# Mixture-of-heads stage: picked query rows fetched by indirect DMA instead of masked copies, both normalisations from one set of moments

## The chip, the core and the metric

The kernel runs on one core of a Trainium2 chip. The metric is the device time of one execution in microseconds (us); the span of a profile is the same thing seen by the hardware profiler. Five engines run their own instruction streams in order: PE (TensorE, matmuls), DVE (VectorE), ACT (ScalarE), POOL (GpSimd) and SP (SyncE, which here only issues transfers). They meet at semaphores. SBUF is on-chip memory, PSUM is where matmuls write, DRAM is device memory.

## The reference, cut to what matters

Two transformer layers are computed for 16 sequences of 256 tokens with 128 channels: causal attention with a linear bias, then a mixture of attention heads and a mixture of experts; then local attention and a gated mixture of experts. The change lies in the mixture of heads alone:

```python
x = layernorm(x)             # layer norm of the layer, kept as the residual s
t = layernorm(s) * w + b     # the block's own norm: input of all projections
gates = softmax over the 2 best of 8 logits (t @ gate_w)
q = (einsum('bsd,edh->bseh', t, q_w) + q_b) * HD ** (-0.5)     # 8 query heads
k = t @ k_w + k_b;  v = t @ v_w + v_b                           # one key, one value head
scores = einsum('bqeh,bkh->beqk', q, k) + relative term of q with rel_table
ctx = einsum('beqk,bkh->bqeh', softmax(scores), v)
out = einsum('bqeh,ehd,bqe->bqd', ctx, o_w, gates) + einsum('bqe,ed->bqd', gates, o_b)
```

Only the two chosen heads of a token have a gate above zero, so the kernel computes scores for two "choices" per token and not for eight heads. What differs is how the query vector of the chosen head comes to each token.

## The kernel before

`mixture_of_heads` (L695) handles one sequence ("batch" b, 0 to 15) of 256 tokens at a time, in two halves of 128 tokens. It is a software pipeline written out by hand: each engine has a loop `for t in steps`, and in step t works on batches t+3 (norms), t+2 (logits, keys, values), t+1 (queries), t (scores, relative term, softmax), t-1 (probabilities times values, spread over experts) and t-2 (output projection). The order of calls in each engine's loop is the order in its queue, and nothing overtakes. Semaphores tie the engines together; `after(engine, sem, n)` waits for n unless n is not positive.

The work the change touches:

* **Queries.** `queries` (PE) computes all 8 heads of a batch into PSUM tiles `q_ps`, channels on partitions: 24 matmuls of 256 columns. `select` (DVE, L1085) copies each head's result under a mask, once per head, into `q_sel`: 8 masked copies of 128x512 a batch. The masks come as `masks` tiles: `turn_picked` (PE) turns the one-hot picks, ACT writes them (`picked_t`, `picked_bf`), SP sends them to DRAM (`mask_scratch`) and reads them back to all partitions (1 MB). `select_bias` (PE) and `add_bias` (DVE, L1116) add the bias; ACT rounds the result to `q_hi` (L965), POOL takes the rest `q_lo` (L870).
* **Norms.** DVE takes moments of x (L1028), POOL the reciprocal deviation (L841), DVE the shift (L1039), ACT writes the normed s into `y_sb` (L979); then the same again on s: L1045, L848, L1056, L986, which writes `tn`. PE turns `tn` (L1206).
* **Spread.** `heads_t` holds the contexts of both choices. POOL multiplies the first by its mask into `spread` (L878, 128x2048), DVE copies the second over it under its mask (L1062).
* **The relative term.** `near` (PE) multiplies the queries with the table, ACT and DVE assemble `band`, SP writes it to DRAM and reads it back shifted (L803, L808, L809); `maxima` (DVE, L1123) adds it to the scores.

Of the kernel before, what the change touches and what calls it, by code (L numbers as in the profile page):

```python
# [17 lines left out]
P = 128  # L18
# [3 lines left out]
EPS = 1e-5  # L22
# [669 lines left out]
QUEUES = 4  # L692


def mixture_of_heads(nc, x_sb, y_sb, w, consts, scratch, scratch_zeroed, mask_scratch, loaded, loads):  # L695
# [3 lines left out]
    with ctx:  # L699
# [8 lines left out]
        def sem(name):  # L708
# [6 lines left out]
        qb = [sb("qb_hi", [EA, HD], F32R), sb("qb_lo", [EA, HD], F32R)]  # L715
        rel_near = sb("rel_near", [P, 2 * P])
        k_bias = sb("k_bias", [P, 2])

        stats = sb("stats", [P, HALVES, 6])
        stats2 = sb("stats2", [P, HALVES, 6])  # L720
        moments = sb("moments", [P, HALVES, 2])
        moments2 = sb("moments2", [P, HALVES, 2])
        var_eps = sb("var_eps", [P, HALVES])
        var_eps2 = sb("var_eps2", [P, HALVES])
        rstd = sb("rstd", [P, HALVES])
        rstd2 = sb("rstd2", [P, HALVES])
        shift = sb("shift", [P, HALVES])
        shift2 = sb("shift2", [P, HALVES])
# [5 lines left out]
        picked = sb("picked", [P, HALVES, CHOICES, EA])  # L734
        shares = [sb(f"shares{i}", [P, ROW_TILES]) for i in range(4)]
        gate_parts = sb("gate_parts", [P, HALVES, CHOICES, EA])
        gates = sb("gates", [P, HALVES, EA])
        gates_t = [sb(f"gates_t{i}", [EA, SEQ]) for i in range(4)]
        picked_t = [sb(f"picked_t{i}", [EA, CHOICES * SEQ], F32R) for i in range(2)]
        picked_bf = sb("picked_bf", [EA, CHOICES * SEQ], BF16)  # L740
        masks = [sb(f"masks{i}", [P, EA, CHOICES, SEQ], BF16) for i in range(4)]

        q_sel = sb("q_sel", [P, CHOICES, SEQ])
        q_full = sb("q_full", [P, CHOICES, SEQ])
# [25 lines left out]
        logit_ps = rel_ps[:, 0, 0:HALVES * EA].rearrange("p (h e) -> p h e", h=HALVES)  # L770
        picked_ps = rel_ps[0:EA, :, :].rearrange("p k t -> p (k t)")

        names = """waited cleared rel_ready qb_turned halved split stats_ready var_ready eps_added rstd_ready shift_ready s_ready
            stats2_ready var2_ready eps2_added rstd2_ready shift2_ready tn_ready tn_turned xt_ready xt_hi_ready xt_lo_ready
            logits_done picked_ready shares_kept gate_parts_ready gates_ready gates_t_ready picked_turned picked_t_ready mask_out
            q_done q_taken bias_done q_ready q_hi_ready q_lo_ready keys_done values_done keys_added keys_hi_ready keys_lo_ready v_ready
# [5 lines left out]
        band_read = [sem(f"band_read{i}") for i in range(2)]  # L782
        scale = HD ** -0.5
        steps = range(-3, BATCH + 2)
# [10 lines left out]
        @block.sync  # L795
        def _(sp):
            def shift_band(b):
# [3 lines left out]
                slab = scratch[b % QUEUES]  # L801
                rows = slab[:, :].rearrange("e (q w) -> q e w", w=SEQ + 1)
                sp.dma_start(rows[:, :, 0:P], band[b % 2][:, :, :]).then_inc(s["band_written"], 16)  # L803
                sp.wait_ge(s["band_written"], 16 * (b + 1))
                after(sp, s["max_found"], b - 1)
                rows = slab[:, 0:P * SEQ].rearrange("e (q w) -> q e w", w=SEQ)
# [4 lines left out]
            def spread_masks(b):  # L811
                sp.wait_ge(s["picked_t_ready"], b + 1)
                after(sp, mask_in[b % 2], 16 * (b // 2))
                sp.dma_start(mask_scratch[b % 2], picked_bf[:, :]).then_inc(s["mask_out"], 16)
                sp.wait_ge(s["mask_out"], 16 * (b + 1))
                after(sp, s["spread_ready"], b - 3)
                sp.dma_start(masks[b % 4][:, :, :, :].rearrange("p e k t -> p (e k t)"),
                             mask_scratch[b % 2].rearrange("e c -> (e c)").unsqueeze(0).broadcast_to([P, EA * CHOICES * SEQ])
                             ).then_inc(mask_in[b % 2], 16)

            sp.wait_ge(scratch_zeroed, 16 * STEPS)
            sp.wait_ge(s["cleared"], 5)
            for t in steps:
                if has(t):
                    shift_band(t)
                if has(t + 2):
                    spread_masks(t + 2)

        @block.gpsimd
        def _(pool):  # L830
            for t in band_in:
                pool.memset(t[:, 0:CHOICES, SEQ - MAXP:SEQ], 0.0).then_inc(s["cleared"], 1)
                pool.memset(t[:, CHOICES:ROW_TILES, 0:MAXP], 0.0).then_inc(s["cleared"], 1)
            pool.memset(q_sel[:, :, :], 0.0).then_inc(s["cleared"], 1)

            def first_deviation(b):
                pool.wait_ge(s["var_ready"], b + 1)
                pool.tensor_scalar(var_eps[:, :], moments[:, :, 1], EPS, None, ALU.add).then_inc(s["eps_added"], 1)
                pool.wait_ge(s["eps_added"], b + 1)
                after(pool, s["s_ready"], b)  # L840
                pool.tensor_tensor(rstd[:, :], var_eps[:, :], half_pow[:, :], ALU.pow).then_inc(s["rstd_ready"], 1)  # L841

            def second_deviation(b):
                pool.wait_ge(s["var2_ready"], b + 1)
                pool.tensor_scalar(var_eps2[:, :], moments2[:, :, 1], EPS, None, ALU.add).then_inc(s["eps2_added"], 1)
                pool.wait_ge(s["eps2_added"], b + 1)
                after(pool, s["tn_ready"], b)
                pool.tensor_tensor(rstd2[:, :], var_eps2[:, :], half_pow[:, :], ALU.pow).then_inc(s["rstd2_ready"], 1)  # L848
# [18 lines left out]
            def queries_low(b):  # L867
                pool.wait_ge(s["q_hi_ready"], b + 1)
                after(pool, s["scores_done"], b - 1)
                pool.tensor_tensor(q_lo[b % 2][:, :, :], q_full[:, :, :], q_hi[b % 2][:, :, :].bitcast(F32),  # L870
                                   ALU.subtract).then_inc(s["q_lo_ready"], 1)

            def spread_first(b):
# [3 lines left out]
                ctx0 = heads_t[:, 0, :, :].rearrange("p h t -> p (h t)").unsqueeze(1).broadcast_to([P, EA, SEQ])  # L877
                pool.tensor_tensor(spread[b % 2][:, :, :], ctx0, masks[b % 4][:, :, 0, :], ALU.mult).then_inc(s["first_spread"], 1)  # L878
# [1575 lines left out]
```

## Time and profile before

| | |
|---|---|
| timed runs | 1551.71 us median of 3 (1551.28 to 1554.58) |
| profiled execution | 1553.93 us, its span 1552.1 us |
| mixture-of-heads stage | 325.8 to 726.9 us of the span |
| PE / DVE / ACT / POOL busy, whole span | 1180.4 / 875.9 / 664.8 / 491.6 us |

A line of the timeline gives start, duration, engine, line, operation, output<-input, shape and count; in brackets stands how long the engine sat idle before it, and what ended that. A row by stretches gives the stretch and its length, then for PE, PEld (weight loads), DVE, ACT and POOL the busy time and the number of instructions, the clock that TensorE was granted as a share of 2.4 GHz (PEclk), the share of time that the 16 transfer engines were busy, and GB/s.

### The profile page before, as it was taken

How to read it: one execution, taken by the hardware profiler on the slowest of the kernel's cores; microseconds unless marked ns; L12 is line 12 of the kernel's file. 1: busy time of each engine (PE TensorE's matmuls, PEld its weight loads, DVE VectorE, ACT ScalarE, POOL GpSimd, SP SyncE). 2: the span in 40 equal slices, each digit the busy share in tenths (PEclk: the TensorE clock that was granted, in tenths of full speed). 3: DMA queues.
4: the chain of work that ended last, by engine and by line, in shares of the span. 5: the costliest groups of instructions: out<-in, count | busy, mean ns of one | idle time of the engine just before them, and what ended most of it. 6: DMA issues, size and time to landing. Idle time of an engine off the chain costs nothing. (4 is left out here: it accounts for less than half of the span.)

```text
span 1552.1 us, 29542 instructions
## 1 busy us (share of the span) xinstructions
PE 1180.4 (76%) x10166; PEld 872.0 (56%) x10166; DVE 875.9 (56%) x2530; ACT 664.8 (43%) x1396; POOL 491.6 (32%) x573
## 2 busy tenths in 40 slices
PE   3999999946787778785788777999999622169991
PEld 2555555435576767674666664555555321169991
DVE  3565665437777877762566654555555322247773
ACT  2466666534544454430333322555554422046550
POOL 3333222013554445442000003232230044635551
PEclk9999999967898888896899995999999855579996
DMA  4544333002221222210970003323222000122226
GB/s 157 185 132 137 132 126 114 34 28 79 83 88 63 79 83 88 64 61 28 345 217 0 0 7 129 124 98 129 113 97 98 1 28 28 42 69 70 77 56 177
DMA packets 89690, 142.24 MB, mean 92 GB/s; under 512 B 8408, under 2 KB 67072, under 8 KB 83088
## 3 DMA queue, kind: packets, MB, share of 16 engines
q1 hardware_dynamic: 81424, 124.81, 24.4%
q0 software_dynamic: 6624, 14.87, 3.1%
q8 instruction: 79, 1.29, 0.4%
q10 hardware_dynamic: 1504, 0.79, 0.2%
q14 instruction: 59, 0.48, 0.1%
HBM read 77.69 MB, written 62.22 MB: 90 GB/s over the span
## 5 line engine op out<-in xcount | busy, mean ns | idle before, releaser
L384 DVE TENSOR_REDUCE a_seg_max<-a_ring 128x6 f32<-128x768 f32 (+1 forms) x256 | 219.6, 858 | 199.5 <-PE a_ring L521 199.5
L328 ACT ACTIVATE a_probs<-a_ring 128x768 f32<-128x768 f32 (+1 forms) x256 | 186.3, 728 | 194.8 <-PE a_ring L531 194.7
L265 POOL TENSOR_TENSOR a_qk_rows<-a_qk,a_qk_rows 128x256 fp32r<-128x256 f32 x64 | 45.3, 728 | 344.3 <-ACT a_qk_rows L301 344.3
L521 PE MATMUL a_ring<-a_strips 31*128 31x256 f32 x1024 | 137.3, 348 | 4.4 <-DMA a_strips<-strip_scratch 4.4
L531 PE MATMUL a_ring<-a_strips 32*128 32x256 f32 x1024 | 129.8, 332 | 0.0
L551 PE MATMUL a_o_ps<-a_probs,a_v_aug 128*32 128x128 f32 (+2 forms) x2048 | 126.4, 319 | 0.0
L521 PEld LDWEIGHTS a_ring<-a_strips 31*128 31x128 f32 x1024 | 81.9, 197 | 68.6 <-issue 63.1
L1085 DVE COPY_PREDICATED moa_q_sel<-moa_masks,moa_q_ps 128x512 f32<-128x512 uint16 x128 | 94.2, 736 | 46.5 <-PE moa_q_ps L1192 43.8
L506 PE MATMUL a_ring<-a_mask_s,ident_bf 128*128 128x256 bf16 (+1 forms) x512 | 110.4, 300 | 0.0
L512 PE MATMUL a_ring<-a_mask_t,ident_bf 128*128 128x256 bf16 (+1 forms) x512 | 103.8, 285 | 3.9 <-DVE a_seg_max L384 2.1
L1835 POOL DMA_INDIRECT returned<-ffn_y_rows,ffn_back_index x78 | 74.7, 957 | 81.9 <-DVE ffn_y_rows L2022 69.7
L1471 ACT ACTIVATE moe_active<-moe_hidden_ps,w_ff_b 128x512 f32<-128x512 f32 x64 | 44.0, 687 | 89.3 <-PE moe_hidden_ps L1605 89.3
L531 PEld LDWEIGHTS a_ring<-a_strips 32*128 32x128 f32 x1024 | 76.9, 185 | 5.5 <-issue 5.4
L1618 PE MATMUL moe_out_ps<-w_ff_w,moe_scaled 128*128 128x128 f32 x512 | 69.6, 279 | 13.1 <-DVE moe_scaled L1547 13.1
L1829 POOL DMA_INDIRECT slots<-ffn_rows,ffn_slot_index x64 | 62.0, 969 | 54.7 <-DVE ffn_slot_index L1961 36.1
L1618 PEld LDWEIGHTS moe_out_ps<-w_ff_w,moe_scaled 128*128 128x128 f32 x512 | 64.2, 191 | 22.8 <-DVE moe_scaled L1547 20.4
L878 POOL TENSOR_TENSOR moa_spread<-moa_heads_t,moa_masks 128x2048 f32<-128x2048 f32 x16 | 65.2, 4074 | 36.9 <-ACT moa_heads_t L947 36.9
L560 PE MATMUL a_misc<-ident,a_o_t 128*128 128x128 f32 x256 | 54.3, 294 | 28.6 <-issue 24.9
L1547 DVE TENSOR_TENSOR moe_scaled<-moe_active,moe_gate_ps 128x512 f32<-128x512 f32 x64 | 43.3, 685 | 54.8 <-ACT moe_active L1471 54.1
L1302 PE MATMUL moa_right_ps<-w_o_w,moa_spread 128*128 128x128 f32 x512 | 69.1, 291 | 0.0
L506 PEld LDWEIGHTS a_ring<-a_mask_s,ident_bf 128*128 128x128 bf16 x512 | 40.8, 101 | 50.2 <-issue 28.9
L1302 PEld LDWEIGHTS moa_right_ps<-w_o_w,moa_spread 128*128 128x128 f32 x512 | 62.8, 200 | 4.2 <-issue 0.7
(340 smaller groups left out, 3061.8 us busy)
## 6 DMA issues: line engine op xcount, KB each, us to landing
a_strips<-strip_scratch SPq DMA_DIRECT2D x32, 1024.0 KB, 4.9
strip_scratch<-a_qk_rows SPq DMA_DIRECT2D x96, 256.0 KB, 2.8
slots<-blank SPq DMA_DIRECT2D x8, 2210.0 KB, 20.2
moa_masks<-mask_scratch SPq DMA_DIRECT2D x16, 1024.0 KB, 4.6
moa_band_in<-band_scratch SPq DMA_DIRECT2D x32, 192.0 KB, 2.6
ffn_slot_in<-slots SPq DMA_DIRECT2D x39, 130.0 KB, 2.2
band_scratch<-moa_band SPq DMA_DIRECT2D x16, 256.0 KB, 3.1
y_sb<-returned SPq DMA_DIRECT2D x16, 256.0 KB, 4.6
```

Source lines behind the costliest of these rows:

```text
L328: act.activation(probs[u % 2][:, lo:lo + 2, :], ring[slot_of["t", u, half]][:, :, cfg.t_at:cfg.t_at + W], ACT.Exp, scale=scale).then_inc(p ...
L384: dve.tensor_reduce(seg_max[:, lo:lo + 2, u % GROUPS, :], src, mybir.AxisListType.X, ALU.max, negate=True).then_inc(s_reduced, 1)
L506: pe.matmul(s_ps[:, j, cfg.s_at + cfg.mask_at:cfg.s_at + cfg.mask_at + cfg.mask_width], ident_bf[:, :], mask_s[:, :], start=True, stop=Fal ...
L512: pe.matmul(t_ps[:, j, cfg.t_at:cfg.t_at + cfg.mask_width], ident_bf[:, :], mask_t[:, :], start=True, stop=False, skip_group_check=True)
L521: mm = pe.matmul(s_ps[:, j, (1 - late) * SEQ:(2 - late) * SEQ], rows[:, 0, late * P:(late + 1) * P], rows[:, 1, :], start=False, stop=(lat ...
L531: mm = pe.matmul(t_ps[:, j, (1 - late) * SEQ:(2 - late) * SEQ], rows[:, 1, late * P:(late + 1) * P], rows[:, 0, :], start=False, stop=(lat ...
L551: mm = pe.matmul(o_ps[i * STRIP:(i + 1) * STRIP, h * P:h * P + n], v[:, h, (u % GROUPS) * GROUP + i, :], probs[u % 2][:, i, at:at + n], st ...
L878: pool.tensor_tensor(spread[b % 2][:, :, :], ctx0, masks[b % 4][:, :, 0, :], ALU.mult).then_inc(s["first_spread"], 1)
L1085: dve.copy_predicated(q_sel[:, :, :], masks[b % 4][:, 2 * pair + i, :, :].bitcast(U16), q_ps[pair % 2][:, i, :].unsqueeze(1).broadcast_to( ...
L1302: mm = pe.matmul(out, spread[b % 2][:, e, cols], w["o_w"][:, e * DIM:(e + 1) * DIM], start=False, stop=(e == EA - 1))
L1618: mm = pe.matmul(out_ps[:, i * P:(i + 1) * P], scaled[c % 2][:, i * P:(i + 1) * P], w["ff_w2"][:, c * DIM:(c + 1) * DIM], start=False, sto ...
L1835: pool.indirect_dma_start(out=returned, out_offset=bass.IndirectOffsetOnAxis(ap=back_index[i % 4][:, h:h + 1], axis=0), in_=y_rows[i % 4][ ...
```

## The change

All 8 query heads are now computed with tokens on partitions (`q_rows`, 128 tokens x 1024), kept in SBUF by ACT (`keep_queries`), written to DRAM (`query_rows`, 512 KB per half batch, `rows_out` on SP), and the two chosen 128-value rows of each token are fetched back by indirect DMA on POOL (`gather`, 4 per batch). `turn_queries` (PE) turns them into PSUM and adds the bias there by a product with the turned picks; ACT makes `q_hi` and DVE (no longer POOL) makes `q_lo`. The 8 masked copies, `q_sel`, `q_full`, `turn_picked` and `select_bias` are gone. The queries are computed in step t+2, one step earlier. Both norms come from one set of moments: DVE writes `tn` straight from x. The masks stay, for the spread alone, in another layout and in 3 buffers. The first context is multiplied by GpSimd as before. There is one more step at the end (22 for 21).

```diff
-        stats2 = sb("stats2", [P, HALVES, 6])
+        q_rows = [sb(f"q_rows{h}", [P, EA * HD]) for h in range(HALVES)]
+        q_pick = [sb(f"q_pick{i}", [P, ROW_TILES, HD]) for i in range(2)]
...
+            def rows_out(b, h):
+                sp.wait_ge(s["q_kept"], 4 * b + 2 * (h + 1))
+                after(sp, gathered[b % 2], ROW_TILES * 16 * (b // 2))
+                sp.dma_start(query_rows[b % 2][h * P * EA:(h + 1) * P * EA, :].rearrange("(p e) d -> p (e d)", e=EA),
+                             q_rows[h][:, :]).then_inc(rows_written[h], 16)
...
+            def deviations(b):
...
+                pool.tensor_scalar(var_eps[:, 0, :], moments[:, :, 1], EPS, None, ALU.add)
+                pool.tensor_scalar(var_eps[:, 1, :], moments[:, :, 1], 1.0 + EPS, EPS * EPS, ALU.mult, ALU.add)
...
-            def queries_low(b):
-                pool.wait_ge(s["q_hi_ready"], b + 1)
...
+            def gather(b, h):
+                pool.wait_ge(s["index_ready"], b + 1)
+                pool.wait_ge(rows_written[h], 16 * (b + 1))
+                after(pool, s["q_turned"], b - 1)
+                for k in range(CHOICES):
+                    i = h * CHOICES + k
+                    pool.indirect_dma_start(out=q_pick[b % 2][:, i, :], out_offset=None, in_=query_rows[b % 2],
+                                            in_offset=bass.IndirectOffsetOnAxis(ap=q_index[b % 2][:, i:i + 1], axis=0)
+                                            ).then_inc(gathered[b % 2], 16)
...
                 if has(t - 1):
                     weigh(t - 1)
-                if has(t + 2):
-                    x_low(t + 2)
-                if has(t + 3):
-                    first_deviation(t + 3)
+                if has(t + 1):
+                    gather(t + 1, 1)
+                if has(t + 3) and t > -3:
+                    deviations(t + 3)
                 if has(t + 2):
                     keys_low(t + 2)
+                if has(t + 2):
+                    gather(t + 2, 0)
                 if has(t - 1):
                     spread_first(t - 1)
-                if has(t + 1):
-                    queries_low(t + 1)
                 if has(t + 3):
-                    second_deviation(t + 3)
+                    x_low(t + 3)
```

ScalarE's loop after the change (`keep_queries` copies one 128x512 PSUM tile into `q_rows`), and the end of VectorE's and TensorE's:

```diff
+                    keys_in(t + 2)
+                    keep_queries(t + 2, 0)
+                    gap(t + 2)
+                    norm_s(t + 3)
+                    heads_out(t - 1)
+                    keep_queries(t + 2, 1)
+                    keep_queries(t + 2, 2)
+                    keep_queries(t + 2, 3)
+                    exponentials(t, 0)
+                    queries_high(t + 1)
+                    exponentials(t, 1)
+                    turned_x(t + 3)
+                    turned_picks(t + 2)
...
+                if has(t - 1):
+                    spread_second(t - 1)
+                if has(t + 1):
+                    queries_low(t + 1)
...
+            def turn_queries(b):
+                pe.wait_ge(s["picks_t_ready"], b + 1)
+                pe.wait_ge(gathered[b % 2], ROW_TILES * 16 * (b // 2 + 1))
...
+                for i in range(ROW_TILES):
+                    half, k = i // CHOICES, i % CHOICES
+                    out = queries_ps[:, k, half * P:(half + 1) * P]
+                    pe.matmul(out, qb_rows[:, i, :], picks_t[b % 5][:, :], start=True, stop=False)
+                    mm = pe.matmul(out, q_pick[b % 2][:, i, :], ident[:, :], start=False, stop=True)
```

POOL's queue in one steady step, before the change (the relative order of the spread, L878, and the rows ahead of it):

```order
L853 TENSOR_TENSOR moa_weighted<-moa_probs,moa_factor 128x1024
L859 TENSOR_TENSOR moa_xt_lo<-moa_xt,moa_xt_hi 128x256
L838 TENSOR_SCALAR moa_var_eps<-moa_moments 128x2
L841 TENSOR_TENSOR moa_rstd<-moa_var_eps,half_pow 128x2
L864 TENSOR_TENSOR moa_keys_lo<-moa_keys,moa_keys_hi 128x512
L878 TENSOR_TENSOR moa_spread<-moa_heads_t,moa_masks 128x2048
L870 TENSOR_TENSOR moa_q_lo<-moa_q_full,moa_q_hi 128x512
```

and after it (L894 are the indirect transfers, two per row; L902 is the same spread):

```order
L874 TENSOR_TENSOR moa_weighted<-moa_probs,moa_factor 128x1024
L894 DMA moa_q_pick<-query_rows,moa_q_index 128x128 x2
L860 TENSOR_SCALAR moa_var_eps<-moa_moments 128x2
L861 TENSOR_SCALAR moa_var_eps<-moa_moments 128x2
L862 TENSOR_SCALAR moa_neg_mean<-moa_moments 128x2
L866 TENSOR_TENSOR moa_rstd<-moa_var_eps,half_pow 128x4
L869 TENSOR_TENSOR moa_shift<-moa_neg_mean,moa_rstd 128x2
L885 TENSOR_TENSOR moa_keys_lo<-moa_keys,moa_keys_hi 128x512
L894 DMA moa_q_pick<-query_rows,moa_q_index 128x128 x2
L902 TENSOR_TENSOR moa_spread<-moa_heads_t,moa_masks 128x2048
L880 TENSOR_TENSOR moa_xt_lo<-moa_xt,moa_xt_hi 128x256
```

The second pair of indirect transfers (batch t+2, first half) now stands between the keys and the spread of batch t-1.

ACT's queue from the keys of batch t+2 on, after the change (L981 are the copies into `q_rows`; the transfer of the first half waits for the second of them; L997 is `heads_out`):

```order
L976 ACTIVATE moa_keys_hi<-moa_keys 128x512
L981 ACTIVATE moa_q_rows<-moa_q_ps 128x512
L987 ACTIVATE moa_r_gap_exp<-moa_r_gap 128x2
L934 ACTIVATE y_sb<-x_sb,moa_shift,moa_rstd 128x128 x2
L997 ACTIVATE moa_heads_t<-moa_left_ps 128x512
```

The two copies of the turned picks that stood behind `heads_out` (L959, L960, 8x512) are now at the end of the step (32x128 and 64x128), the two activations that wrote `tn` have gone, and four copies of 128x512 have come in.

SP's queue in one step, before the change (band out, band in, picks out, masks in):

```order
L803 DMA band_scratch<-moa_band 128x4x128
L808 DMA moa_band_in<-band_scratch 128x2x192
L809 DMA moa_band_in<-band_scratch 128x2x192
L814 DMA mask_scratch<-moa_picked_bf 8x512
L817 DMA moa_masks<-mask_scratch 128x4096
```

and after it:

```order
L802 DMA mask_scratch<-moa_picked_bf 32x128
L815 DMA band_scratch<-moa_band 128x4x128
L807 DMA moa_masks<-mask_scratch 128x4096
L822 DMA moa_band_in<-band_scratch 128x2x192
L823 DMA moa_band_in<-band_scratch 128x2x192
L828 DMA query_rows<-moa_q_rows 128x1024 x2
```

The masks of the next batch now go between the band's way out and its way back, and the two query transfers stand last.

## Rows read from the trace of the kernel before

**Rows 1.** Busy us of PE, PEld, DVE, ACT, POOL; PEclk: nine steps, then drain

```profile
443.70:642.90 199.20, 161.62 (x1053) 142.01 (x1053) 156.14 (x458) 96.06 (x260) 99.11 (x81) 0.89 0.24 78
642.90:726.90 84.00, 65.35 (x367) 54.60 (x367) 41.94 (x95) 22.41 (x64) 29.21 (x14) 0.80 0.12 38
```

**Rows 2.** Timeline of PE: the first matmul of `near`, steps 1 and 14

```profile
376.22 0.58 PE L1190 MATMUL moa_rel_ps<-moa_rel_hi,moa_q_lo 128*128 128x256 f32 x1 [3.64 <-POOL moa_q_lo L870]
...
664.12 0.36 PE L1190 MATMUL moa_rel_ps<-moa_rel_hi,moa_q_lo 128*128 128x256 f32 x1
```

**Rows 3.** Waits from 420 to 640 us: total, times, longest

```profile
PE moa_x_ps L1203 <- ACT moa_tn L986: 40.5, 10, 4.4
```

**Rows 4.** Timeline of PE around the gaps of two successive steps

```profile
513.67 0.59 PE L1203 MATMUL moa_x_ps<-ident,moa_gates 128*8 128x128 f32 x2 [4.01 <-ACT moa_tn L986]
...
518.03 0.41 PE L1191 MATMUL moa_q_ps<-moa_xt_lo,moa_qw_hi 128*128 128x256 f32 x1
518.24 0.41 PE L1192 MATMUL moa_q_ps<-moa_xt_hi,moa_qw_hi 128*128 128x256 f32 x1
...
529.22 2.05 PE L1302 MATMUL moa_right_ps<-w_o_w,moa_spread 128*128 128x128 f32 x16
...
535.99 0.50 PE L1203 MATMUL moa_x_ps<-ident,moa_gates 128*8 128x128 f32 x2 [4.01 <-ACT moa_tn L986]
...
539.64 0.28 PE L1191 MATMUL moa_q_ps<-moa_xt_lo,moa_qw_hi 128*128 128x256 f32 x1
539.76 0.28 PE L1192 MATMUL moa_q_ps<-moa_xt_hi,moa_qw_hi 128*128 128x256 f32 x1
...
541.12 0.64 PE L1263 MATMUL moa_left_ps<-ident,moa_weighted 128*128 128x128 f32 x4
```

**Rows 5.** Timeline of ACT, one step

```profile
520.25 0.60 ACT L929 ACTIVATE moa_probs_t<-moa_left_ps 128x512 f32<-128x512 f32 x1 [2.45 <-PE moa_right_ps L1263]
...
521.22 1.14 ACT L938 ACTIVATE moa_keys<-moa_x_ps,moa_k_bias 128x64 f32<-128x64 f32 x4
522.39 0.63 ACT L942 ACTIVATE moa_keys_hi<-moa_keys 128x512 fp32r<-128x512 f32 x1
...
529.71 0.88 ACT L979 ACTIVATE y_sb<-x_sb,moa_shift,moa_rstd 128x128 f32<-128x128 f32 x2 [1.16 <-DVE moa_shift L1039]
...
542.23 0.60 ACT L929 ACTIVATE moa_probs_t<-moa_left_ps 128x512 f32<-128x512 f32 x1 [2.12 <-PE moa_right_ps L1263]
```

**Rows 6.** Timeline of POOL, one step

```profile
525.58 4.07 POOL L878 TENSOR_TENSOR moa_spread<-moa_heads_t,moa_masks 128x2048 f32<-128x2048 f32 x1 [1.21 <-ACT moa_heads_t L947]
529.62 1.27 POOL L870 TENSOR_TENSOR moa_q_lo<-moa_q_full,moa_q_hi 128x512 fp32r<-128x512 f32 x1
```

**Rows 7.** Timeline of DVE, the same step

```profile
527.19 0.69 DVE L1116 TENSOR_TENSOR moa_q_full<-moa_q_sel,moa_q_ps 128x512 f32<-128x512 f32 x1
527.80 1.87 DVE L1039 SCALAR_TENSOR_TENSOR moa_shift<-moa_moments,moa_rstd 128x2 f32<-128x2 f32 x1
...
534.94 2.45 DVE L1062 COPY_PREDICATED moa_spread<-moa_masks,moa_heads_t 128x2048 f32<-128x2048 uint16 x1
```

**Rows 8.** Transfers: queue, count, KB each, us from issue to landing

```profile
strip_scratch<-a_qk_rows SPq DMA_DIRECT2D x96, 256.0 KB, 2.8
...
band_scratch<-moa_band SPq DMA_DIRECT2D x16, 256.0 KB, 3.1
w_ff_w<-in_ff_w POOLq DMA_DIRECT2D x2, 512.0 KB, 5.9
```

**Rows 9.** Indirect transfers of 128 rows on POOL, from the last stage

```profile
1260.37 0.96 POOL L1829 DMA_INDIRECT slots<-ffn_rows,ffn_slot_index  x1 [0.30 <-issue]
1261.64 0.96 POOL L1829 DMA_INDIRECT slots<-ffn_rows,ffn_slot_index  x1 [0.30 <-issue]
```

**Rows 10.** Groups of the stage: busy us, mean ns

```profile
L1085 DVE COPY_PREDICATED moa_q_sel<-moa_masks,moa_q_ps 128x512 f32<-128x512 uint16 x128 | 94.2, 736 | 46.5 <-PE moa_q_ps L1192 43.8 <-issue 0.2
L859 POOL TENSOR_TENSOR moa_xt_lo<-moa_xt,moa_xt_hi 128x256 fp32r<-128x256 f32 x16 | 11.7, 733 | 10.4 <-ACT moa_xt_hi L915 10.4
```

More of the change, by code:

```diff
@@ L782, in mixture_of_heads @@
         band_read = [sem(f"band_read{i}") for i in range(2)]
+        rows_written = [sem(f"rows_written{h}") for h in range(HALVES)]
         scale = HD ** -0.5
-        steps = range(-3, BATCH + 2)
+        steps = range(-3, BATCH + 3)
         def has(b):
@@ L902, in _, with norm_s @@
-            act.activation(rel[0][:, :], rel_near[:, :], ACT.Copy).then_inc(s["halved"], 1)
-            act.wait_ge(s["qb_turned"], 1)
-            act.activation(qb[0][:, :], right_ps[0:EA, 0:HD], ACT.Copy).then_inc(s["halved"], 1)
+            def norm_s(b):
+                act.wait_ge(s["shift_ready"], b + 1)
+                for h in range(HALVES):
+                    ins = act.activation(tile(y_sb, b, h), tile(x_sb, b, h), ACT.Identity, bias=shift[:, h:h + 1], scale=rstd[:, 0, h:h + 1])
+                ins.then_inc(s["s_ready"], 1)
@@ L967, in exponentials @@
-            def exponentials(b):
-                act.wait_ge(s["neg_max_ready"], b + 1)
-                after(act, s["weighted_ready"], b - 1)
-                after(act, s["inv_ready"], b)
-                for i in range(ROW_TILES):
+                act.activation(heads_t[:, :, :, :].rearrange("p h k t -> p (h k t)"), left_ps[:, :], ACT.Copy).then_inc(s["heads_ready"], 1)
+            def exponentials(b, half):
+                if half == 0:
+                    act.wait_ge(s["neg_max_ready"], b + 1)
+                    after(act, s["weighted_ready"], b - 1)
+                    after(act, s["inv_ready"], b)
+                for i in range(half * CHOICES, (half + 1) * CHOICES):
@@ L982, in norm_out @@
-            def norm_out(b):
-                act.wait_ge(s["shift2_ready"], b + 1)
-                after(act, s["tn_turned"], b)
-                for h in range(HALVES):
-                    ins = act.activation(tn[:, h, :], tile(y_sb, b, h), ACT.Identity, bias=shift2[:, h:h + 1], scale=rstd2[:, h:h + 1])
-                ins.then_inc(s["tn_ready"], 1)
+                if half == 1:
+                    ins.then_inc(s["probs_ready"], 1)
+            norm_s(0)
+            act.wait_ge(loaded, loads)
@@ L1119, in maxima, with queries_low @@
+            def queries_low(b):
+                dve.wait_ge(s["q_hi_ready"], b + 1)
+                after(dve, s["rel_done"], 2 * (b - 1))
+                dve.tensor_tensor(q_lo[b % 2][:, :, :], queries_ps, q_hi[b % 2][:, :, :].bitcast(F32), ALU.subtract).then_inc(s["q_lo_ready"], 1)
             def maxima(b):
@@ L2305, in two_layers @@
         blank_out = sem("blank_out")
+        gathered = [sem(f"gathered{i}") for i in range(2)]
         zeros_set = sem("zeros_set")
```

476 lines of the change are left out of this document (220 added, 256 removed).

## The prediction, made before the changed kernel was run

> **What bounds it now.** I read the busy times by stretch first. In nine steady steps, 199.2 us, PE is busy 161.6 us and DVE 156.1, ACT and POOL about half [rows 1]; so a step has 18.0 us of PE and 17.3 of DVE. From the first `near` of step 1 to that of step 14, 13 steps take 664.12 - 376.22 = 287.9 us, 22.15 each [rows 2]. The waits then say where PE's other 4 us go: ten times 4.05 us, all for `tn` [rows 3]. The timeline of PE shows one such gap per step and what comes behind it [rows 4]: after 4.01 us of idleness matmuls of 256 columns follow each other at 0.21 us (518.03 to 518.24), later at 0.12 (539.64 to 539.76). These are TensorE's two levels, 1.2 and 2.4 GHz; the low one lasted at least to 518.24 from 513.67 in one step and was over by 539.64 from 535.99 in the next: 4.6 and under 3.7 us. Both the DVE load and the `tn` gap are what the change removes. The question is what each step waits for afterwards.
>
> **What goes.** DVE loses 8 masked copies of 0.736 us, 5.9 us a step [rows 10]. `tn` comes without the second round of moments. Neither can be worth more than the new chain allows. PE loses the pick and bias products and gains `turn_queries`: 16 products of 128x128 in fp32, 2.05 us by the row of the same shape [rows 4]; its load stays at 18 to 19 us and would bound a step near 18.5.
>
> **What comes: one chain around the step.** POOL's spread of batch t-1 now stands behind two indirect transfers for batch t+2, these wait for that batch's rows to be in DRAM, and the rows for ACT. DVE's `queries_low(t+1)`, which releases the next step's first matmul, stands behind `spread_second(t-1)`, so behind POOL's spread. Nothing on this way can be overtaken. From the first `near` matmul of a step to the next:
>
> 1. `near`, `scores`, `near`: 24 matmuls. At the high clock 24 x 0.12 = 2.9 us plus 0.1; at the low one 24 x 0.21 = 5.1 plus 0.2. PE has been idle for some 6 us ahead of them (below), and after 4 us it restarted low [rows 4]. Low for 4.5 us, near the longer of the two cases, then high: **4.9** (3.0 to 5.3).
> 2. `turn_probs` until ACT starts on its result: 541.12 to 542.23, **1.1** [rows 4, 5]. `weighted` is no wait: DVE's factors come at 0.3, POOL's product at 2.4.
> 3. ACT, in order: the two copies, keys and their rounding take 520.25 to about 522.9, 2.7 [rows 5], and some 0.2 more since PE's logits now stand ahead of the keys; then `q_rows` copy 0.5 (520.25 to 520.74 is the pitch of such a copy, half of the way to 521.22 [rows 5]), gap 0.1, `norm_s` 0.8 [rows 5], `heads_out` 0.5, second copy 0.6 and 0.1 of hand-over: **5.5**. PE has delivered both query tiles by then.
> 4. Rows to DRAM, 512 KB from SP's queue. No row has this. 256 KB the same way took 2.8 and 3.1, 512 KB the other way on POOL's queue 5.9 [rows 8]. It is nearest to the former, with the 0.7 us that the second 256 KB would add: **3.5** (2.8 to 5.9). SP is free: the band is ready at about 6.0, its write lands 3.1 later, the two reads have gone out by 9.9, and this transfer's turn is at 4.9 + 1.1 + 5.5 = 11.5.
> 5. Two indirect transfers on POOL: pitch 1.27, last one 0.96 [rows 9]: **2.3** (1.9 without the 0.30 between them, to 3).
> 6. Spread: **4.1** [rows 6].
> 7. DVE then wants its masked copy, whose mask and data both lie in SBUF, while POOL goes on to `x_low`, 0.73 [rows 10]. In the trace DVE's shift, two values a lane out of SBUF, began at 527.80 and took until 529.67, the end of POOL's spread at 529.65 [rows 6, 7]; DVE's L1116, which reads PSUM, had run beside the spread. So **0.7** (0 if DVE gets in first).
> 8. `spread_second` 2.45 [rows 7], `queries_low` 0.69 as L1116 [rows 7], hand-over 0.1: **3.2**.
>
> Sum 25.3 us, against 22.15: +3.15 a step. PE's own work ends at about 19, so its gap is some 6 us and moves from `tn` to `q_lo`. The other in-order waits are shorter: `maxima` gets its band at about 12.5 (those reads, at most 3 us), so `tn` is ready by 14.8 for a turn that PE's load puts at 16; `turn_queries`, at about 14, finds the second pair of its rows fetched at 2.4 + 2.3 + 3.
>
> On item 4 the Trainium skill ("DMA: Bandwidth & Descriptors", Anatomy of one DMA) has a fit for GpSimd's queue, 2.0 us and the bytes over 436 GB/s. By it the transfer takes 3.2 and the sum is 25.0, an estimate from that page. On item 7 ("SBUF — State Buffer", SBUF: two separate sides) it says that GpSimd and a Vector instruction with two SBUF inputs take turns for whole instructions, and whoever starts first goes first. By that rule `x_low` costs its full 0.73 if POOL is first and nothing if DVE is; the held shift agrees with the former.
>
> **Ends.** The chain binds where batch t+2 and batch t-1 both exist, steps 1 to 13: 13 x 3.15 = +41. Start-up: before, `near` of step 1 came at 376.2 - 325.8 = 50.4 us into the stage. After, by the same prices: 8 until the weights are split and the bias rows loaded, 13 for step -2 (it ends with rows, gathers, `x_low`), 9.5 to the first `near`, 16.3 for step 0, 46.8; -4 (-8 to +6). Drain: from `near` of step 14 before 726.9 - 664.1 = 62.8, after 17.3 for step 14 and 43 for the last heads, spread and projection at the low clock, 60.3; -2 (-5 to +3). Net **+35 us**.
>
> The profiled execution took 1553.9 us, so 1589; it lies 2 us above the median of the timed runs, against which I give **1586 us**, slower by 2.2%. A difference under 0.2% (3 us) can't be told from none here.
>
> **Rivals.**
> *A, the step is PE's (faster).* If the rows are in DRAM and fetched before the contexts are ready, POOL goes from `keys_low` to the spread at 10.9 and the step is PE's 18.5: 13 x -3.65 - 6 = -53, 1498. For it: everything that bounded the step before is removed. Against it: by items 1 to 4 the rows land at 15, 4 us after the contexts; items 3 to 5 would have to shrink by 6 us. The sign turns at a chain of 22.6, 2.7 us under my sum, which item 1 and one of items 4 and 7 at their lower ends nearly give. Everything under that: 15%.
> *B, the clock holds.* Item 1 is 3.0: 23.4 a step, 13 x 1.25 - 6 = +10, 1562. For it: PE works in one unbroken piece of 17 us between gaps. Against: the gap is longer than the one behind which the clock was low every time. With item 7 at zero too, 1553. 15%.
> *C, transfers collide.* The masks' 1 MB, the band's reads and the rows go through one queue within 5 us; item 4 at 5.9 gives 27.7: 13 x 5.55 - 6 = +66, 1618. For it: 512 KB twice a step is twice the traffic that the stage had. Against: the stage's engines of transfer were busy a quarter of the time (0.24) [rows 1]. 13%.
> *D, the words and the code.* The first context was multiplied by POOL before too (L878), so that part of the change moves nothing; this is in the sum and has no chance of its own.
>
> **Chances.** My case, 1566 to 1605: 57%. B 15%, C 13%, A with its near side 15%. The range reaches from B with item 7 at zero, 1553, to C, rounded down at 1615. Faster by over 0.2% is A, 15%, within 0.2% 5% out of B, slower 80%.
>
> **What the changed profile would show.** Steps of 25.3 us; PE waiting about 6 us a step on DVE's `queries_low`, no longer on `tn`; POOL idle 4 to 5 us ahead of L894, released by the transfer query_rows<-moa_q_rows; ahead of the spread no wait for `heads_t`; that transfer landing in 3.5 us; L894 at 0.96 us and a pitch of 1.27; DVE's L1070 at 3.1 us instead of 2.45; `near` at a pitch of 0.21. I am wrong if POOL's spread waits for the contexts, if PE's longest wait is elsewhere, or if step times fall under 22.

## The result

| kernel | median us | runs | ratio to before (95%) |
|---|---|---|---|
| before | 1551.8 | 1551.3 to 1554.6 | |
| after | 1596.6 | 1587.1 to 1599.0 | 1.027 (1.023 to 1.032) |

Slower by 2.7%; 1586 was predicted. The profiled execution took 1596.45 us. The page of after, and its busy times from `near` of step 1 to that of step 14 (the 13 steps of the prediction) and from there to the stage's end, beside [rows 1]:

```profile
span 1594.0 us, 29358 instructions
PE 1213.8 (76%) x10121; PEld 882.4 (55%) x10121; DVE 772.9 (48%) x2326; ACT 666.0 (42%) x1412; POOL 536.4 (34%) x639
```

```profile
374.63:712.86 338.23, 259.97 (x1444) 213.67 (x1445) 140.13 (x487) 139.33 (x392) 177.31 (x164) 0.87 0.35 117
712.86:769.70 56.84, 44.65 (x244) 35.50 (x244) 15.51 (x37) 10.95 (x30) 19.84 (x8) 0.83 0.15 45
```

A step takes 338.23 / 13 = 26.02 us, where it took 22.15 [rows 2]. DVE, busy 17.3 us a step before [rows 1], is busy 10.8; PE, at the same 0.87 to 0.89 of its clock, 20.0 (with the time of its low clock). No engine is busy for the whole step, which points to a chain through several of them (e1 below tests it). The waits of the stage (total, times, longest) name the chain's links; they answer to [rows 3]:

```profile
DVE moa_spread L1070 <- POOL moa_spread L902: 95.9, 14, 13.5
POOL moa_q_pick L894 <- issue: 88.5, 48, 7.1
PE moa_rel_ps L1192 <- DVE moa_q_lo L1116: 80.5, 16, 8.9
DVE moa_score_ps L1122 <- DMA moa_band_in<-band_scratch: 52.4, 16, 7.3
```

PE's wait for `tn` is all but gone (1.7 us in the stage) and one for `queries_low` stands in its place. One step, followed through the timelines of PE, ACT, SP, POOL and DVE (in order of time; start, duration, engine, line; in brackets the idle time ahead and what ended it; the SP row is two writes, the first issued at 541.05; the rows answer to [rows 4 to 7]):

```profile
529.54 0.58 PE L1192 MATMUL moa_rel_ps<-moa_rel_hi,moa_q_lo 128*128 128x256 f32 x1 [6.53 <-DVE moa_q_lo L1116]
...
534.54 0.60 PE L1263 MATMUL moa_left_ps<-ident,moa_weighted 128*128 128x128 f32 x4
...
535.62 0.60 ACT L963 ACTIVATE moa_probs_t<-moa_left_ps 128x512 f32<-128x512 f32 x1 [0.49 <-PE moa_right_ps L1263]
...
541.05 3.68 SPq L828 DMA_DIRECT2D query_rows<-moa_q_rows  x2
...
545.61 1.09 POOL L894 DMA_INDIRECT moa_q_pick<-query_rows,moa_q_index  x1 [5.53 <-issue]
547.00 0.95 POOL L894 DMA_INDIRECT moa_q_pick<-query_rows,moa_q_index  x1 [0.31 <-issue]
547.98 4.07 POOL L902 TENSOR_TENSOR moa_spread<-moa_heads_t,moa_masks 128x2048 f32<-128x2048 f32 x1
552.00 0.73 POOL L880 TENSOR_TENSOR moa_xt_lo<-moa_xt,moa_xt_hi 128x256 fp32r<-128x256 f32 x1
...
552.08 2.94 DVE L1070 COPY_PREDICATED moa_spread<-moa_masks,moa_heads_t 128x2048 f32<-128x2048 uint16 x1 [5.95 <-POOL moa_spread L902]
...
555.64 0.58 PE L1192 MATMUL moa_rel_ps<-moa_rel_hi,moa_q_lo 128*128 128x256 f32 x1 [5.86 <-DVE moa_q_lo L1116]
```

Read it as the prediction's list: 5.00 us to `turn_probs` (predicted 4.9), 1.08 to ACT (1.1), 5.43 to the write's issue (5.5), **4.56** from the issue to the first indirect transfer (3.5), 2.37 for the two transfers (2.3), 4.02 spread (4.1), 3.64 for `x_low`'s hold, masked copy and `queries_low` (0.7 + 3.2). They add up to the 26.10 between the two PE rows. ACT's `heads_t`, which the spread needs, was written by 540.5: for 7 us nothing but the order on POOL kept the spread back.

Over all 13 steps the same seven links take 4.84, 1.12, 5.44, **4.63**, 2.36, 4.07 and 3.56 us on average, together 26.02. The fourth varies most, from 3.67 to 6.13 us; its longest case:

```profile
486.91 3.68 SPq L828 DMA_DIRECT2D query_rows<-moa_q_rows  x2
...
493.04 1.11 POOL L894 DMA_INDIRECT moa_q_pick<-query_rows,moa_q_index  x1 [7.10 <-issue]
```

### The profile page after: what moved, and what is told of

It is laid out like the page before. It is cut to its first block and busy times, and to the rows that moved or that the text cites. A ratio compares the mean times of both kernels' runs of the same rounds, so it can differ in the third digit from the quotient of the medians.

```text
span 1594.0 us, 29358 instructions
## 1 busy us (share of the span) xinstructions
PE 1213.8 (76%) x10121; PEld 882.4 (55%) x10121; DVE 772.9 (48%) x2326; ACT 666.0 (42%) x1412; POOL 536.4 (34%) x639
## 3 DMA queue, kind: packets, MB, share of 16 engines
q8 instruction: 78, 1.28, 0.3%
## 5 line engine op out<-in xcount | busy, mean ns | idle before, releaser
L894 POOL DMA_INDIRECT moa_q_pick<-query_rows,moa_q_index x64 | 63.4, 991 | 98.1 <-issue 88.5
L1070 DVE COPY_PREDICATED moa_spread<-moa_masks,moa_heads_t 128x2048 f32<-128x2048 uint16 x16 | 45.0, 2815 | 95.9 <-POOL moa_spread L902 95.9
L1192 PE MATMUL moa_rel_ps<-moa_rel_hi,moa_q_lo 128*128 128x256 f32 x64 | 26.0, 407 | 80.5 <-DVE moa_q_lo L1116 80.5
L958 ACT ACTIVATE moa_band<-moa_rel_ps 128x256 f32<-128x256 f32 x32 | 12.3, 384 | 147.5 <-PE moa_rel_ps L1194 147.5
L902 POOL TENSOR_TENSOR moa_spread<-moa_heads_t,moa_masks 128x2048 f32<-128x2048 f32 x16 | 65.2, 4072 | 19.6 <-ACT moa_heads_t L997 19.3
```

Of the source, the lines that this page charges most:

```text
L894: pool.indirect_dma_start(out=q_pick[b % 2][:, i, :], out_offset=None, in_=query_rows[b % 2], in_offset=bass.IndirectOffsetOnAxis(ap=q_ind ...
L902: pool.tensor_tensor(spread[b % 2][:, :, :, :], heads_t[:, :, 0, :].unsqueeze(2).broadcast_to([P, HALVES, EA, P]), masks[b % 3][:, :, 0, : ...
```

## The experiments

Times are medians; "step" is the distance between the first band copies (ACT, L958) of steps 1 and 14, divided by 13; after has 26.02 by it, before 21.87 (22.15 from `near` to `near`). "Stage" is the end of the mixture of heads, 726.9 in before and 769.8 in after. It is the finer measure: what follows the stage is the same code, and took from 821 to 831 us in the fourteen profiles, for a cause that I didn't trace.

| run | median | ratio (95%) | step | stage |
|---|---|---|---|---|
| e1_gather_behind_spread | 1496.3 | 0.966 (0.962 to 0.969) | 18.22 | 667.3 |
| e7_queries_low_first | 1569.7 | 1.010 (1.008 to 1.012) | 23.66 | 745.5 |
| e3_masks_last | 1582.6 | 1.019 (1.017 to 1.021) | 24.74 | 749.7 |
| e2_filler_matmuls | 1584.7 | 1.022 (1.019 to 1.024) | 24.48 | 751.4 |
| e5_norm_part_alone | 1523.4 | 0.980 (0.979 to 0.982) | 20.19 | 696.1 |
| e6_masks_last_x_low_later | 1490.3 | 0.958 (0.957 to 0.960) | 18.13 | 665.8 |
| e8_masks_last_queries_low_first | 1506.4 | 0.970 (0.968 to 0.972) | 19.16 | 678.1 |
| e9_no_query_bias | 1503.8 | 0.966 (0.964 to 0.969) | 18.54 | 672.9 |
| e11_no_bias_tn_first | 1508.9 | 0.971 (0.968 to 0.974) | 18.93 | 676.0 |
| e12_bias_matmuls_together | 1499.4 | 0.967 (0.964 to 0.970) | 18.66 | 668.9 |
| e13_tn_first | 1497.7 | 0.964 (0.963 to 0.966) | 18.63 | 668.2 |
| e14_spread_behind_picks | 1494.2 | 0.962 (0.961 to 0.964) | 18.44 | 664.5 |

### Is it the chain?

```diff
                 if has(t + 2):
                     keys_low(t + 2)
-                if has(t + 2):
-                    gather(t + 2, 0)
                 if has(t - 1):
                     spread_first(t - 1)
+                if has(t + 2):
+                    gather(t + 2, 0)
```

> After, with one edit: on GpSimd the two indirect transfers of the first half of step t+2 stand behind the spread of step t-1 instead of ahead of it. Theory (the chain of the prediction: the 512 KB write, then the transfers, then the spread, then VectorE's masked copy and queries_low, set the step): the spread of the step at 529.54 would start at about 540.2, when heads_t is there, instead of 547.98, and end near 544.3; the masked copy then waits for maxima and the tn rows, to about 546.1, ends near 548.8, queries_low 549.4. The step falls from 26.0 us to 20 to 21, so 13 steps give 65 to 78 us, and more where TensorE's clock stays up: 1500 to 1532 us. Rival (the transfers are not in the chain; TensorE, ScalarE or the band reads bound the step anyway): 1590 to 1597 us.

1496.3 us, 100 us below after and 57 below its own runs of before (1553.2), by moving one call. From `near` of step 1 to that of step 14 (windows, as above) PE is now busy throughout, with its clock at 0.98; POOL and DVE in one step:

```profile
375.50:612.50 237.00, 234.09 (x1444) 189.45 (x1443) 149.88 (x486) 138.63 (x389) 194.75 (x163) 0.98 0.50 167
```

```profile
512.22 0.19 DVE L1109 TENSOR_TENSOR moa_picks<-moa_picks,moa_shares 128x32 f32<-128x32 f32 x1
512.24 4.12 POOL L902 TENSOR_TENSOR moa_spread<-moa_heads_t,moa_masks 128x2048 f32<-128x2048 f32 x1 [0.48 <-ACT moa_heads_t L997]
...
517.83 2.46 DVE L1070 COPY_PREDICATED moa_spread<-moa_masks,moa_heads_t 128x2048 f32<-128x2048 uint16 x1
...
518.77 2.31 POOL L894 DMA_INDIRECT moa_q_pick<-query_rows,moa_q_index  x1 [0.31 <-issue]
```

The spread waits for `heads_t` and for nothing else. The second write still lands 2.65 us after its issue, and the second transfer now takes 2.31 us where it took 0.95, but PE no longer waits for what stands behind them. The rival, that another engine bounds the step at 26 us anyway, is out.

The same knot can be cut on DVE:

```diff
-                if has(t - 1):
-                    spread_second(t - 1)
                 if has(t + 1):
                     queries_low(t + 1)
+                if has(t - 1):
+                    spread_second(t - 1)
```

> After, with one edit: on VectorE queries_low of step t+1 stands ahead of the masked copy of step t-1. Theory: what TensorE waits for in its 4.5 to 8.9 us gap needs nothing of the spread, only q_hi, which ScalarE has written by 547.7; the near matmuls then start at about 548.5 instead of 555.64. But factors, which stand behind the masked copy, still come at about 555.5, the weighting of GpSimd ends near 557.8, and turn_probs, 3 to 5 us behind the near matmuls, now waits for it, where it came at 560.6: 2 to 3.5 us a step are gained, not 7: 1550 to 1570 us, and the wait moves to the transposes of the probabilities (L1263). Rival (the order on VectorE is worth the whole gap): under 1520 us; rival (nothing, since GpSimd's spread bounds the step through the masked copy): 1590 to 1597.

1569.7 us. The gain is of the expected size and not the whole gap, but the wait went elsewhere than I said. Waits of the stage:

```profile
PE moa_rel_ps L1192 <- DVE moa_band L1083: 41.3, 14, 4.1
POOL moa_weighted L874 <- DVE moa_factor L1078: 44.4, 15, 7.1
```

It is the second `near`, which needs DVE's half of the band; that copy stands, like the factors, behind the masked copy. What is overtaken on DVE must be all that the next step needs.

### The parts that were off, or rivals

The masks' read moved on SP:

```diff
-                if has(t + 1):
-                    masks_in(t + 1)
                 if has(t):
                     shifted_band(t)
                 if has(t + 2):
                     rows_out(t + 2, 0)
                     rows_out(t + 2, 1)
+                if has(t + 1):
+                    masks_in(t + 1)
```

> After, with one edit: SyncE issues the read of the masks (1 MB to SBUF) behind the two writes of the projected rows instead of ahead of the band reads. Theory (the rows' write takes 4.56 us from issue to the first indirect transfer, not the 3.5 of the prediction, because it shares the DMA engines with the masks): the time from the second write's issue to the first transfer falls to about 3.5, maxima wait less than 52.4 us in all for the band reads, and the step falls by about 1 us: 1578 to 1588 us. Rival (4.56 us is what a 256 KB write and the wake-up behind it cost by themselves): no change, 1592 to 1600 us, the 4.5 us stay.

1582.6 us. SP's write and the first transfer of a step, and the waits of maxima:

```profile
507.94 3.67 SPq L828 DMA_DIRECT2D query_rows<-moa_q_rows  x2
511.30 1.09 POOL L894 DMA_INDIRECT moa_q_pick<-query_rows,moa_q_index  x1 [4.34 <-issue]
```

```profile
DVE moa_score_ps L1122 <- DMA moa_band_in<-band_scratch: 25.3, 15, 6.2
```

From issue to transfer 3.36 us here, 3.35 to 3.88 over the 13 steps, mean 3.51. In after the 13 steps had 3.67 to 6.13, mean 4.63. So 1.1 us of item 4 came with the place of the masks' 1 MB, which was issued 5 us earlier and took 5.6 to land; that is most of the 1.28 us by which the step fell, and maxima's wait for the band reads halves too. How the masks did it stays open: in after the last band read landed 1.7 to 3.3 us behind the write's issue and in e3 at most 1.1, so they can have delayed the write directly or through the band reads. This is rival C with a size of 1.1 us, not the 2.4 it was given.

On this item the Trainium skill ("DMA: Bandwidth & Descriptors", Anatomy of one DMA) has 2.0 us and the bytes over 436 GB/s for GpSimd's queue, by an estimate from that 3.2 us for these 512 KB. SP's queue, with the masks out of the way, took 3.51 to the first transfer.

Twenty matmuls more, at the end of PE's step:

```diff
                 if has(t - 2):
                     project(t - 2, 1)
+                if has(t + 1) and has(t - 1):
+                    after(pe, s["q_kept"], 4 * min(t + 3, BATCH))
+                    for _ in range(20):
+                        pe.matmul(q_ps[1][:, :], kw[0][:, :], qw[0][:, 0:QUAD * HD], start=True, stop=True)
```

> After, with 20 matmuls of 512 columns more in each step, at the end of TensorE's step ahead of its gap, with a result that nothing reads and the next projection overwrites. Theory (the first 4.65 us behind each gap run at the lower clock because TensorE idled): the 24 matmuls from near to near take 3.0 us instead of 5.0, and the step, which runs through them, falls by 1.5 to 2 us: 1568 to 1580 us, with a mean granted clock above 0.881. Rival (the fillers only lengthen the gap, or the clock falls for another reason): 1595 us or more, near to near stays 5.0.

1584.7 us, 12 better than after; less than expected. The clock held in ten of the 13 steps: 0.902 over the execution against 0.881, and from the first `near` to `turn_probs` it is, in this step, 573.20 to 576.16, 2.96 us where after's step above has 5.00:

```profile
566.80 4.83 PE L1342 MATMUL moa_q_ps<-moa_qw_hi,moa_kw_hi 128*128 128x512 f32 x20
573.20 0.38 PE L1192 MATMUL moa_rel_ps<-moa_rel_hi,moa_q_lo 128*128 128x256 f32 x1 [1.57 <-DVE moa_q_lo L1116]
...
576.16 0.60 PE L1263 MATMUL moa_left_ps<-ident,moa_weighted 128*128 128x128 f32 x4
```

The step fell by 1.54 and not by 2: in steps 1, 2 and 7 the link still took 4.45 to 5.29 us, so its average fell from 4.84 to 3.37 only, while the write's link stayed at 4.54 for 4.63. The stage ends 18.4 us earlier; what follows it took 6.5 us longer. So rival B's premise is right in size (4.84 - 2.95 = 1.9 us a step on item 1) but needed help: in steps 2 to 13 of after PE was idle 4.5 to 8.9 us ahead of `near`, and the clock was low behind it each time.

Both normalisations as one map, on the kernel before, and nothing else of the change:

```diff
                 if has(t):
                     maxima(t)
+                if has(t + 3):
+                    norm_out(t + 3)
...
-                if has(t + 3):
-                    norm_s(t + 3)
-                    shift_s(t + 3)
```

> The kernel before with one part of the change alone: both normalisations as one map (no second statistics, three small GpSimd operations and one power over four columns, VectorE writes tn from x behind maxima, ScalarE's second map is gone). Query selection, masks and the order of everything else stay as before. Theory: before, TensorE waited 66.2 us in 16 gaps for ScalarE's tn rows; that wait goes and TensorE's own work, some 18.5 us a step, bounds the step: 22.15 falls to 18.5 to 19.5, 13 steps give 35 to 48 us: 1504 to 1518 us. The slowness of after then comes from the query part alone. Rival (VectorE's masked copies or queries_low of GpSimd take the place of the wait): 1535 to 1552 us.

1523.4 us, between the two. PE's waits from 420 to 640 us:

```profile
PE moa_rel_ps L1164 <- DVE moa_band L1050: 21.6, 11, 2.1
PE moa_x_ps L1177 <- DVE moa_v L1109: 7.2, 10, 0.7
```

Of the 4 us gap per step [rows 3], 2 went; DVE with its masked copies, busy 32.3 to 32.6 us of most stretches of 40, came late with the band instead. So this part of the change is worth -30 us, and the query part, as ordered in after, +73.

### What bounds it once the chain is cut

e6 is e1 with e3's move and this one on POOL; e8 is e1 with the moves of e3 and e7:

```diff
                 if has(t - 1):
                     weigh(t - 1)
+                if has(t + 2):
+                    x_low(t + 2)
...
-                if has(t + 3):
-                    x_low(t + 3)
```

> The kernel of e1_gather_behind_spread with SyncE's masks read behind the rows' writes and GpSimd's x_low behind the next weighting. Theory: that kernel's steady step of 17.96 us is TensorE without a gap, so what shortened the chain before is worth nothing now: 1490 to 1498 us, the same. Rival (the chain still shares the bound, in the steps where TensorE has small gaps and in start-up): 1480 us or less. Against: x_low comes later by 1.9 us, which could hold TensorE's queries, and then it is slower, above 1500.

> The kernel of e1_gather_behind_spread with SyncE's masks read behind the rows' writes and VectorE's queries_low ahead of the masked copy. Theory (TensorE bounds it): the same within 5 us, 1490 to 1498 us. Rival (small gaps and the ends of the pipeline still pass through queries_low): 1480 to 1488 us.

e6, at 1490.3, is the fastest of all, 6 us under e1. Only 1.5 of them lie in the stage, so its theory, the same, holds there. e8 lost 10 us against e1, which neither side of its expectation had. POOL and DVE of e8, one step:

```profile
498.59 4.08 POOL L902 TENSOR_TENSOR moa_spread<-moa_heads_t,moa_masks 128x2048 f32<-128x2048 f32 x1 [0.30 <-ACT moa_heads_t L997]
498.74 3.97 DVE L1109 TENSOR_TENSOR moa_picks<-moa_picks,moa_shares 128x32 f32<-128x32 f32 x1
```

An operation of 0.19 us takes 3.97, until the spread's end; below, such an operation is called held. In the step of e1 shown above it began 0.02 us ahead of the spread and took 0.19. Next in DVE's order are `maxima`, which in e1 began beside the spread, at 515.56; in e8 they don't before its end (502.64). This happens in 12 of the 13 steps of e8.

What it costs a step can be read in e1 itself, where the same operation lost the race in two late steps:

```profile
584.82 4.07 POOL L902 TENSOR_TENSOR moa_spread<-moa_heads_t,moa_masks 128x2048 f32<-128x2048 f32 x1 [0.31 <-ACT moa_heads_t L997]
584.96 3.98 DVE L1109 TENSOR_TENSOR moa_picks<-moa_picks,moa_shares 128x32 f32<-128x32 f32 x1
```

Those two steps took 18.56 and 18.55 us, the eight ahead of them 17.95 to 18.02. So 4 us lost on VectorE were 0.6 us of e1's step, and the 1.4 us by which e8's steps are longer than e1's are not fully explained by this hold.

e1 without the bias products in `turn_queries`:

```diff
-                    pe.matmul(out, qb_rows[:, i, :], picks_t[b % 5][:, :], start=True, stop=False)
-                    mm = pe.matmul(out, q_pick[b % 2][:, i, :], ident[:, :], start=False, stop=True)
+                    mm = pe.matmul(out, q_pick[b % 2][:, i, :], ident[:, :], start=True, stop=True)
```

> The kernel of e1_gather_behind_spread without the four matmuls a step that add the chosen bias rows to the queries (the bias is left out of the result). They take 0.415 us each. Theory (TensorE bounds each step now): the step falls by 1.66 us, 14 steps give 23 us: 1470 to 1476 us. Rival (something else stands just below TensorE: the band reads that maxima wait for, or GpSimd): less than half of it, 1485 us or more.

PE had 2.25 us a step less to do (the four q_pick products, eight passes of PE, took 1.05 us, with the bias products between them 3.3), and the kernel was 7 us slower than e1 by the medians, 5.6 by the stage. Steps alternate between 17 and 20 us with the race between the same two operations: those in which L1109 is held took 19.8 to 20.1 us (once 18.6), most others 16.9 to 17.6. PE now waits for `tn`, which stands behind maxima, 26.4 us in the stage. Rows of two successive steps, first DVE's, then POOL's:

```profile
478.09 0.19 DVE L1109 TENSOR_TENSOR moa_picks<-moa_picks,moa_shares 128x32 f32<-128x32 f32 x1
495.34 3.96 DVE L1109 TENSOR_TENSOR moa_picks<-moa_picks,moa_shares 128x32 f32<-128x32 f32 x1
```

```profile
478.16 4.08 POOL L902 TENSOR_TENSOR moa_spread<-moa_heads_t,moa_masks 128x2048 f32<-128x2048 f32 x1 [0.52 <-ACT moa_heads_t L997]
495.17 4.08 POOL L902 TENSOR_TENSOR moa_spread<-moa_heads_t,moa_masks 128x2048 f32<-128x2048 f32 x1 [0.29 <-ACT moa_heads_t L997]
```

The next three have this on DVE; e12 also has the products of `turn_queries` in two groups:

```diff
-                if has(t):
-                    maxima(t)
                 if has(t + 3) and t > -3:
                     norm_out(t + 3)
+                if has(t):
+                    maxima(t)
...
+                for i in range(ROW_TILES):
+                    pe.matmul(outs[i], qb_rows[:, i, :], picks_t[b % 5][:, :], start=(i == 0), stop=False)
+                for i in range(ROW_TILES):
+                    mm = pe.matmul(outs[i], q_pick[b % 2][:, i, :], ident[:, :], start=False, stop=(i == ROW_TILES - 1))
```

> The kernel of e9_no_query_bias (the bias of the queries is left out) with VectorE's tn rows ahead of maxima and the masks read last on SyncE. In that run TensorE waited 26.4 us in 13 gaps for the tn rows, which stand behind maxima and with them behind the band reads, and the eight passes over q_pick took 1.05 us where the eight pairs with the bias took 3.3. Theory (only this order kept the gain away): the wait goes, the step is TensorE's, 17.96 less 2.25 = 15.7, and 13 steps give 29 us against e6_masks_last_x_low_later's 1490: 1458 to 1470 us. Rival (VectorE or GpSimd, whose operations hold each other, bound the step at 17 us or more): 1480 us or more, with another wait in place of that for tn.

> The kernel of e6_masks_last_x_low_later with VectorE's tn rows ahead of maxima and, in turn_queries, the four bias matmuls (64 rows deep) first and then the four of q_pick (128 deep), instead of in turns. All of the reference is computed. Theory (each change between the two kinds costs TensorE its overlap: in turns a matmul takes 0.415 us, q_pick's alone took 0.26): the eight matmuls take 2.1 to 2.4 us instead of 3.3, TensorE bounds the step, 13 steps give 12 to 16 us: 1474 to 1480 us. Rival (the bias matmuls are slow by themselves, or another wait takes the place): 1486 to 1492 us.

> The control for e12: the kernel of e6_masks_last_x_low_later with VectorE's tn rows ahead of maxima and nothing else. Theory: TensorE has no gap there in the steady steps, so nothing changes: 1486 to 1494 us. Rival (maxima, and with them the exponentials and the weighting, come 0.6 us later and TensorE waits for the weighting): above 1496 us.

All three theories missed. e11 took 1508.9 us, on its rival's side: from 420 to 640 us PE waits 6.8 us for `tn` and 21.5 for `queries_low`. e13, at 1497.7, is where its rival had it, but PE's wait is for `queries_low` (4.1 us), not for the weighting; it costs 2.4 us of the stage against e6, and in most of its steps a small two-input operation, L1106, takes 4.05 us. e12, at 1499.4, is above both of its ranges. Its grouped products do cost what was expected, 2.25 us for 3.3 (rows of PE), yet PE only waits the more, 16.9 us for `queries_low` from 420 to 640:

```profile
498.08 1.16 PE L1245 MATMUL moa_q_ps<-moa_picks_t,moa_qb_rows 64*128 64x128 f32 x8
499.17 1.16 PE L1247 MATMUL moa_q_ps<-ident,moa_q_pick 128*128 128x128 f32 x8
```

Last, e12 with a wait by which the small operations always win:

```diff
                 if has(t - 1):
+                    if has(t + 2):
+                        pool.wait_ge(s["gate_parts_ready"], t + 3)
                     spread_first(t - 1)
```

> The kernel of e12_bias_matmuls_together, in which GpSimd's spread also waits for the last small operation of VectorE's share (the picks rows, L1109). All of the reference is computed. In e8, e9, e11, e12 and e13 one of the two-input operations of share, 0.19 us by itself, fell into the spread and took 3.96 to 3.99 us, until the spread's end; in e1 and e6 they ended 0.02 to 0.1 us ahead of it. Theory (that hold is what VectorE's chain to tn, maxima and queries_low lost, and why removed TensorE work brought nothing): the spread starts 0.1 to 0.5 us later, VectorE keeps its 4 us, TensorE's waits for queries_low (26.2 us in e12) mostly go, the step falls from 18.6 to 16.8 to 17.3 us: 1472 to 1482 us. Rival (the hold cost nothing, since VectorE waits for the band reads and for GpSimd's spread anyway): 1490 to 1500 us.

1494.2 us, in the rival's range: the picks took 0.19 us every time, and the hold went to the next operation in line, DVE's `tn` rows (0.6 us for the two by themselves):

```profile
494.14 4.37 DVE L1067 TENSOR_SCALAR moa_tn<-x_sb,moa_moments,moa_rstd 128x128 f32<-128x128 f32 x2
494.31 4.12 POOL L902 TENSOR_TENSOR moa_spread<-moa_heads_t,moa_masks 128x2048 f32<-128x2048 f32 x1 [0.73 <-DVE moa_picks L1111]
```

The stage gained 4.4 us on e12, not the 17 and more expected. That a hold of some 4 us falls on whichever such operation is due is shown in six kernels, and in the last steps of e1 and e6; that it is what keeps the steps of e12 and e14 above PE's own 16.9 us (72.8 us busy in 80, by 18.6) is argued from these rows and stays open. Against it stand the 0.6 us that it cost a step of e1. The kernel that would settle it, e6 with e12's grouping and e14's wait but `maxima` directly behind the picks, was not run.

On the hold the Trainium skill ("SBUF — State Buffer", SBUF: two separate sides) says that the port pair shared by GpSimd and VectorE is locked for a whole instruction between a GpSimd operation that reads SBUF and VectorE operations with two SBUF inputs or in a two-port mode. The traces agree as far as they go: L1109 and L1106 have two SBUF inputs and were held, `maxima` with PSUM among its inputs was not (0.43 us inside e1's spread). e14's L1067 (L1065 elsewhere) has one tensor from SBUF and per-lane scalars and was held too; whether it runs in a two-port mode no run shows.

## Why the prediction was right

**The mechanism** was right: PE's gap moved from `tn` to `queries_low`, POOL idled 4.6 to 7.1 us ahead of L894 (4 to 5 were forecast) and had no wait for contexts in steps 1 to 13, and e1 shows that this chain alone made the kernel slow. Without it, rival A's world, the kernel takes 1496 us; the working of rival A gave 1498. Off the chain, `maxima` of the step shown began at 14.2 us and not 12.5, and `tn` was ready at 16.6 and not 14.8; PE hardly waited for it.

**The size**, +42.5 us in the profiled executions where +35 was forecast:

* Steps: 13 x 3.87 = +50, forecast +41. The mis-sized term is item 4: 3.5 us, measured 4.63 on average, 15 us in 13 steps. It was costed as a transfer by itself; without the masks' read ahead of it in the queue it takes 3.51, and that read adds the rest (e3).
* Item 1, the low clock behind PE's gap, was forecast at 4.9 and took 4.84; items 2, 3, 5 and 6 are within 0.1. Items 7 and 8 together took 3.56 where 3.9 were forecast, which hides 4 of the 15 us: `x_low`'s hold cost the masked copy 2.94 - 2.45 = 0.49 us, neither the 0.7 of the sum nor the full 0.73 that the prediction has by rule. In step 13 of after, which has no `x_low`, the copy took 2.43.
* Start-up: `near` of step 1 at 374.63 - 325.8 = 48.8 us, forecast 46.8, before 50.4. Drain: 56.9, forecast 60.3, before 62.8. The net -7.5 instead of -6 hides two misses of 2 and 3.4 us of opposite sign.
* The timed medians are 10.6 us above the forecast (1596.6 for 1586), the profiled execution 7.5 above (1596.45 for 1589): the 3 us that the forecast took off between the two were not there in after.

**The rivals.** B (the clock holds) did not happen by itself; made to happen, it gave 12 us, where its 1562 was 24 under the forecast. C did happen, at 1.1 us a step. D was so by the code.

**PE's load** was forecast at 18 to 19 us a step. In after it is 20.0, at 0.87 of the clock, and e1's step, which is PE's, takes 18.2. That e1 comes so near to 18.5, and to rival A's 1498, is partly luck: the products of `turn_queries` took 3.3 us where the prediction put 2.05, but PE ran at 0.98 of its clock in e1, while the 18.0 us of before that the forecast starts from were read at 0.89.

## What to carry to other kernels

When a change puts a transfer and its reader into an in-order queue, ask what stands behind them there; in this kernel moving one call past the spread was worth 100 us, the change itself 45 the other way. Price a transfer together with what its queue has issued shortly before: here that was 1.1 us on 3.5. Once a step has no slack, fix the order of VectorE's operations on SBUF against GpSimd's long ones: a race decided by some 0.1 us was worth 4 us on VectorE, though only 0.6 us of a step of e1. In these traces `maxima`, which read PSUM, ran beside the spread unhindered.

## What the chip showed unexpectedly

* Two kinds of fp32 product in turns (64 rows deep, 128 deep) cost PE 0.415 us each; the same in two groups of four 0.28 (2.25 / 8, e12), q_pick's alone 0.26 (e9).
* An indirect transfer, 0.95 us on GpSimd, took 2.31 where VectorE's masked copy ran beside it (e1, 518.77 against 517.83 to 520.29), and 2.1 to 3.2 in all 13 steps of e1.
* Twenty matmuls a step that compute nothing needed made the kernel 12 us faster, by the clock (e2).
